# Two fp16 convolutions retiled by column parity, channel and four rows, and ScalarE's normalise step moved in the frequency layer

## The chip, the cores and the metric

One core of one Trainium2 chip. The metric is the device time of one execution in microseconds (us), the median of the runs.

## The reference

Input x is (32, 16, 256, 256) in fp32: 32 images, 16 channels. Four layers, each `x = x + conv(gn(x))`, where `gn` is a group norm with 8 groups of two channels and no learned scale:

```
...
x = x + _L0_conv_ref(_gn(x), L0_conv_weight, L0_conv_attn_w1, ...)   # 3x3, zero pad, weights mixed per image
x = x + _L1_conv_ref(_gn(x), L1_conv_weight)                         # 3x3, circular, written with FFTs
x = x + _L2_conv_ref(_gn(x), L2_conv_w_real, L2_conv_w_imag, ...)    # rfft, complex 3x3 conv on the spectrum, irfft
x = x + _L3_conv_ref(_gn(x), L3_conv_weight_int8, ...)               # 3x3 on inputs quantised to 8 bits
```

In the first layer each image's weights are a softmax mix of four sets, from the image's channel means. Results are fp32.

## The kernel before

The layers run one after the other in `network`, each in its own block, with the images between them in device memory (`x1`, `x2`, `x3`), and `group_parameters` (some 10 us) between layers.

**Both convolutions** are one function, `convolution` (`c0` and, with `circular`, `c1`). The 128 partitions are 16 channels times 8 rows of the image; the free dimension is 32 such blocks of rows (`NB`) and 256 columns. A step k handles `CB` = 4 blocks, 1024 columns, in two PSUM banks of 512; 8 steps make an image, and one run of the loop body two images. ScalarE's `high` writes the normalised input as fp16 (`xp`, part 0), VectorE's `low` the rest (part 1). SyncE and ScalarE copy the first and last rows of blocks to `hp` (`copy_halo`), where the neighbouring block needs them. TensorE's `conv` computes a bank with 12 matmuls: for each of three column shifts high x high, high x low and low x high weights over `xp`, then three over `hp`, whose 96 partitions hold all three products. VectorE's `results` adds the input and takes statistics; ScalarE's `store` writes the result. In `c0`, VectorE's `mix_experts` mixes four sets of 768 weight columns (`acc`), ScalarE's `high_weights` and GpSimd's `low_weights` split them. In `c1`, `row_sums` projects the rows on three waves, in 12 matmuls a step on 64 output columns, alternating between the halves of the array, and `carry` moves the projections through the weights once an image. The frequency layer needs them for the image's upper and lower edge.

Each engine runs its own written-out order: `steps` calls `step` for k = 0, 1, ..., and `stage(fn, u, k, lag, ...)` calls fn for step k - lag. Order between engines is by semaphores (`wait_ge`, `then_inc`); `hold` is a wait in an instruction of its own.

**The frequency layer** (`frequency_layer`) works on pairs of 8-row blocks, 16 to an image, 512 in all. ScalarE: `normalise` (L1243) writes `fl_xn`; GpSimd's `fold` (L1283) adds and subtracts the mirrored columns to `fl_sd`; ScalarE's `high` (L1199) and GpSimd's `low_part` (L1289) split that into `fl_xp`; SyncE transposes it by DMA to `fl_xt`. TensorE: `transform` (L1109, 24 matmuls in halves), `mixing` (L1124, 48), `inverse` (L1139 to L1143, 14). ScalarE (L1204, L1211) and VectorE (L1316) split what comes out, `fl_z` and `fl_yt`. In one step k, ScalarE runs `high(k)`, `normalise(k + 2)`, `spectra(k - 2)`, `mixed(k - 3)`, `store(k - 5)`. TensorE runs `transform(k - 2)`, which needs `fl_z` of the pair before to be taken out of PSUM, `mixing(k - 3)` and `inverse(k - 4)`.

**The last layer** (`quantised_convolution`) is a convolution tiled as before, with 6 matmuls a bank of 512 columns (L1593, L1597).

## Time and profile before

| what | value |
| --- | --- |
| time, median of 3 runs | 6747.09 us (6745.23 to 6748.85) |
| profiled execution | 6749.51 us, span 6747.7 us |
| TensorE busy (matmuls) | 6135.5 us, 91% |
| VectorE busy | 5123.9 us, 76% |
| ScalarE busy | 3628.9 us, 54% |
| GpSimd busy | 1528.0 us, 23% |
| mean granted TensorE clock | 0.969 |
| matmuls | 63602 |

A profile is one execution. PE is TensorE's matmuls, PEld its weight loads, DVE VectorE, ACT ScalarE, POOL GpSimd, SPq and ACTq the queues on which SyncE and ScalarE issue DMAs. Matmuls are pipelined, so where one group follows another the start of the next is the better end of the first. L516 is line 516 of the kernel.

### The profile page before, as it was taken

The numbers are of one execution on the slowest core, as the hardware profiler recorded it, in microseconds if no ns is written. First come the engines' busy times: TensorE is split into PE (matmuls) and PEld (weight loads), VectorE is DVE, ScalarE is ACT, GpSimd is POOL, SyncE is SP. The second block draws the span as 40 slices with busy tenths as digits, with TensorE's granted clock in tenths as the row PEclk, the third lists the DMA queues.
The fourth block names the chain that finished last, engine by engine and source line by source line (L and its number), as shares of the span: only waits on it lengthen the run. The fifth ranks groups of instructions, "written<-read, shape, count | busy, mean of one in ns | idle before, by whom it ended". The sixth has DMA issues, their size and how long they took to land. (4 is left out here: it accounts for less than half of the span.)

```text
span 6747.7 us, 181498 instructions
## 1 busy us (share of the span) xinstructions
PE 6135.5 (91%) x63602; PEld 3846.9 (57%) x63602; DVE 5123.9 (76%) x8004; ACT 3628.9 (54%) x5338; POOL 1528.0 (23%) x1692
## 2 busy tenths in 40 slices
PE   5999999996999999999089999999999999969998
PEld 2444444442444444444078888888888888833333
DVE  5999899995666666655768777787878788878888
ACT  5666666643444444443145555555555555558888
POOL 2000000001000000000345555455555555500000
PEclk9999999998999999999589999999999999989999
DMA  5666666654666666664067777787777787879999
GB/s 176 222 215 219 222 217 214 221 187 156 204 201 198 202 203 198 200 201 164 2 153 167 160 160 161 159 166 156 168 158 163 159 169 164 170 251 369 371 371 347
DMA packets 1011933, 1342.99 MB, mean 199 GB/s; under 512 B 652781, under 2 KB 658159, under 8 KB 1010927
## 3 DMA queue, kind: packets, MB, share of 16 engines
q1 hardware_dynamic: 861806, 897.60, 49.7%
q10 hardware_dynamic: 149504, 437.14, 20.0%
q8 instruction: 385, 6.31, 0.4%
q14 instruction: 238, 1.94, 0.1%
HBM read 543.31 MB, written 536.87 MB: 160 GB/s over the span
## 5 line engine op out<-in xcount | busy, mean ns | idle before, releaser
L516 PE MATMUL c_ps<-c_xp,c_wt 128*128 128x512 f16 (+1 forms) x9216 | 2182.1, 382 | 143.6 <-DMA c_hp<-c_xp 74.0
L516 PEld LDWEIGHTS c_ps<-c_xp,c_wt 128*128 128x128 f16 x9216 | 894.1, 98 | 1241.3 <-issue 184.0
L1124 PE MATMUL fl_pm<-mix,fl_z 128*128 128x128 f16 (+1 forms) x24576 | 1150.0, 207 | 2.0 <-issue 2.0
L1124 PEld LDWEIGHTS fl_pm<-mix,fl_z 128*128 128x128 f16 x24576 | 1094.8, 99 | 59.2 <-issue 15.9
L760 DVE SCALAR_TENSOR_TENSOR c_ys<-c_ps,c_xs 128x512 f32<-128x512 f32 x1024 | 684.2, 686 | 536.0 <-PE c_ps L524 535.1
L524 PE MATMUL c_ps<-c_hp,c_wt 96*128 96x512 f16 (+1 forms) x3072 | 843.3, 383 | 0.0
L1139 PE MATMUL fl_pi<-fl_idft,fl_yt 128*128 128x256 f16 x6144 | 813.5, 273 | 0.0
L1289 POOL TENSOR_TENSOR fl_xp<-fl_sd,fl_xp 128x512 f16<-128x512 f32 x512 | 594.7, 1162 | 912.9 <-ACT fl_xp L1199 912.0
L1283 POOL TENSOR_TENSOR fl_sd<-fl_xn 128x256 f32<-128x256 f32 x1024 | 724.6, 729 | 302.6 <-ACT fl_xn L1243 232.1
L742 DVE TENSOR_TENSOR c_xp<-c_xf,c_xp 128x1024 f16<-128x1024 f32 x512 | 624.7, 1220 | 181.8 <-ACT c_xp L606 131.9
L766 DVE BATCH_NORM_STATS2 c_stats<-c_ys 128x6 f32<-128x512 f32 x1024 | 653.4, 680 | 0.0
L603 ACT ACTIVATE c_xf<-c_xs,par 128x1024 f32<-128x1024 f32 x256 | 317.8, 1241 | 532.0 <-DVE c_ys L760 249.4
L1139 PEld LDWEIGHTS fl_pi<-fl_idft,fl_yt 128*128 128x128 f16 x6144 | 566.7, 98 | 59.1 <-DVE fl_yt L1316 0.2
L1243 ACT ACTIVATE fl_xn<-fl_xs,pars 128x512 f32<-128x512 f32 x512 | 413.9, 809 | 296.1 <-DMA fl_xs<-x 282.9
L1211 ACT ACTIVATE fl_yt<-fl_pm 128x512 f16<-128x512 f32 x512 | 304.8, 595 | 465.8 <-PE fl_pm L1124 465.2
L1109 PE MATMUL fl_pd<-fl_dft,fl_xt 128*64 128x129 f16 x12288 | 452.9, 223 | 93.4 <-DVE fl_z L1316 46.7
L1316 DVE SCALAR_TENSOR_TENSOR fl_z<-fl_pd,fl_z 128x516 f16<-128x516 f32 x512 | 353.9, 691 | 212.6 <-ACT fl_z L1204 194.3
L1316 DVE SCALAR_TENSOR_TENSOR fl_yt<-fl_pm,fl_yt 128x512 f16<-128x512 f32 x512 | 353.1, 690 | 204.9 <-ACT fl_yt L1211 200.4
L1593 PE MATMUL qc_ps<-qc_xq,base3h 128*128 128x510 bf16 (+1 forms) x1536 | 418.8, 382 | 91.6 <-DMA qc_hq<-qc_xq 74.7
L1199 ACT ACTIVATE fl_xp<-fl_sd 128x512 f16<-128x512 f32 x512 | 321.4, 628 | 316.7 <-issue 163.8
L1109 PEld LDWEIGHTS fl_pd<-fl_dft,fl_xt 128*64 128x64 f16 x12288 | 370.1, 110 | 208.7 <-issue 160.2
L524 PEld LDWEIGHTS c_ps<-c_hp,c_wt 96*128 96x128 f16 x3072 | 280.4, 98 | 362.6 <-issue 60.7
(169 smaller groups left out, 7395.1 us busy)
## 6 DMA issues: line engine op xcount, KB each, us to landing
x<-c_ys ACTq DMA_DIRECT2D x512, 512.0 KB, 3.9
c_xs<-in_x SPq DMA_DIRECT2D x256, 512.0 KB, 4.2
c_xs<-x SPq DMA_DIRECT2D x256, 512.0 KB, 4.1
fl_xs<-x SPq DMA_DIRECT2D x1024, 128.0 KB, 3.0
x<-fl_ys ACTq DMA_DIRECT2D x512, 256.0 KB, 3.9
qc_xs<-x SPq DMA_DIRECT2D x256, 512.0 KB, 5.5
out<-qc_ys SPq DMA_DIRECT2D x256, 512.0 KB, 4.6
c_hp<-c_xp SPq DMA_DIRECT2D x1024, 32.5 KB, 2.4
```

The source lines that it names most:

```text
L516: nc.tensor.matmul(ps[i % BANKS][:, :, to], wt[:, we, w, :], xp[:, d, slot, 2 * j:2 * j + 2, frm], start=s == 1 and n == 0, stop=False)
L524: last = nc.tensor.matmul(ps[i % BANKS][:, :, to], wt[0:96, we, 3 + s, :], hp[0:96, e, at:at + 2, frm], start=False, stop=s == 2)
L742: last = nc.vector.tensor_tensor(xp[:, 1, slot, :, data], xf[:, k % 2], xp[:, 0, slot, :, data], ALU.subtract)
L760: nc.vector.scalar_tensor_tensor(out=out, in0=ps[(2 * k + j) % BANKS][:], scalar=1.0 / (XSCALE * WSCALE), in1=xs[:, x_slot(e, q), 2 * j:2 ...
L766: nc.vector.bn_stats(stats[:, e, 2 * p + j, :], ys[:, slot, 2 * j:2 * j + 2, :]).then_inc(stats_done, 1)
L1109: last = nc.tensor.matmul(ps_d[64 * ri:64 * ri + 64, b, NK * h:NK * h + NK], xt[:, k % 2, d, b, ri, 64 * h:64 * h + 64], dft16[:, w, ri, : ...
L1124: last = nc.tensor.matmul(bank[:, i0:i1, h, :], z[:, k % 2, d, b, h, shift:shift + 128], mix[:, w, g, 64 * c0:64 * c1], start=shift == 1 a ...
L1139: nc.tensor.matmul(to, yt[:, k % 2, d, b, i, :], idft16[:, w, i, :], start=i == 0 and n == 0, stop=False)
L1283: last = nc.gpsimd.tensor_tensor(sd[:, k % 2, :, f], xn[:, k % 2, :, 0:128], xn[:, k % 2, :, 255:127:-1], op)
L1289: nc.gpsimd.tensor_tensor(xp[:, k % 2, 1], sd[:, k % 2], xp[:, k % 2, 0], ALU.subtract).then_inc(x_low, 1)
L1316: return nc.vector.scalar_tensor_tensor(out=parts[1], in0=src, scalar=scale, in1=parts[0], op0=ALU.mult, op1=ALU.subtract)
L1593: nc.tensor.matmul(to_ps[:, :, to], wq[:, 0, s, :], xq[:, q, 2 * j:2 * j + 2, frm], start=s == 1, stop=False)
```

## The change

Layout of both fp16 convolutions: the 128 partitions are now 2 column parities x 16 channels x 4 rows, with the even columns of the image on the first 64 and the odd ones on the last 64; the free dimension is 64 blocks of four rows and 128 columns. A step is 8 blocks of 128 columns, again two banks of 512. The neighbour columns of an output are then: for both parities the column of the other parity at the same index (in the same full-width matmul), and for the even ones the odd column before, for the odd ones the even column behind. These are done in halves: 64 output columns of the array each, with inputs shifted one way or the other. A bank is 3 full and 6 half matmuls over `xp`, 2 full and 4 half ones over `hp`, which now has 128 partitions (high and low part). Halo copies are four of 32 rows a step, all from SyncE. The mixed weights have 512 columns instead of 768. `row_sums` are full-width: 24 matmuls of 128 columns a step. `c1` stores each step in two DMAs, one a parity, so that `x2` lies as (image, 64, block, parity, column), and the frequency layer reads it with channels and 8 rows on the partitions as before, columns by parity; its tables are permuted to fit. The last convolution and its output keep that column order and do the two side shifts in two matmuls each. The host permutes the input and output. In the frequency layer, ScalarE's `normalise` moves behind `mixed`. In `kernel`, `by_blocks` makes the new weight tables.

```diff
...
 def convolution(...)
-    PITCH, DATA = (W + 4, 2) if circular else (W, 0)
+    NB, CB, W, BANK = 64, 8, 128, 4
+    PITCH, DATA = W + 4, 2
...
+    here, before, behind = [slice(DATA + s, DATA + s + W) for s in (0, -1, 1)]
...
-        def copy_halo(dma, e, q, side, first, n, to, j):
+        def copy_halo(dma, e, q, side, first, n, to, part):
 
-            at, part = 32 * j + 16 * side, j % 2
-            dma.dma_start(hp[at:at + 16, e, to:to + n].rearrange("p b w -> p (b w)"),
-                          xp[slice(0 if side else R - 1, 128, R), part, p_slot(e, q), first:first + n]
+            at = 64 * part + 32 * side
+            dma.dma_start(hp[at:at + 32, e, to:to + n].rearrange("p b w -> p (b w)"),
+                          xp[slice(0 if side else 3, 128, 4), part, p_slot(e, q), first:first + n]
...
             def row_sums(e, p):
-                for pair in range(2):
+                for b in range(CB):
                     for n, (w, d) in enumerate(((0, 0), (0, 1), (1, 0))):
-                        for half in range(2):
-                            b = 2 * pair + half
-                            last = nc.tensor.matmul(ps_sum[e][64 * half:64 * half + 64, 0:W],
-                                                    rowf[:, CB * order[p] + b, w, :],
+                        last = nc.tensor.matmul(ps_sum[e][:, 0:W], rowf[:, CB * order[p] + b, w, :],
+                                                xp[:, d, p_slot(e, order[p]), b, here],
...
-                    for s in (1, 0, 2):
-                        to, frm = columns[s]
-                        for n, (w, d) in enumerate(((s, 0), (s, 1), (6 + s, 0))):
-                            nc.tensor.matmul(ps[i % BANKS][:, :, to], wt[:, we, w, :],
-                                             xp[:, d, slot, 2 * j:2 * j + 2, frm],
-                                             start=s == 1 and n == 0, stop=False)
+                    bank, blocks = ps[i % BANKS], slice(BANK * j, BANK * j + BANK)
+                    at = CB * q + BANK * j + 1
+                    for w, d in ((0, 0), (0, 1), (1, 0)):
+                        nc.tensor.matmul(bank[:], wt[:, we, w, 0, :], xp[:, d, slot, blocks, here],
+                                         start=w == 0 and d == 0, stop=False)
+                    for w, d in ((0, 0), (0, 1), (1, 0)):
+                        for half, column in enumerate((before, behind)):
+                            nc.tensor.matmul(bank[64 * half:64 * half + 64], wt[:, we, w, 1, 64 * half:64 * half + 64],
+                                             xp[:, d, slot, blocks, column], start=False, stop=False)
                     if circular and j == 1:
                         row_sums(e, p)
...
+                    for w in range(2):
+                        nc.tensor.matmul(bank[:], wt[:, we, w, 2, :], hp[:, e, at:at + BANK, here],
+                                         start=False, stop=False)
+                    for w in range(2):
+                        for half, column in enumerate((before, behind)):
+                            last = nc.tensor.matmul(bank[64 * half:64 * half + 64],
+                                                    wt[:, we, w, 3, 64 * half:64 * half + 64],
+                                                    hp[:, e, at:at + BANK, column], start=False, stop=w == 1)
...
-                act.dma_start(y[u * 2 + k // NQ, :, CB * q:CB * q + CB, :], ys[:, slot]).then_inc(stored[slot], 16)
+                if circular:
+                    for parity in range(2):
+                        act.dma_start(y[t, :, blocks, parity], ys[64 * parity:64 * parity + 64, slot]
+                                      ).then_inc(stored[slot], 16)
...
-                stage(upper_halos, u, k, 0, first, TWO)
...
 def frequency_layer(...)
-                    sp.dma_start(xs[64 * h:64 * h + 64, k % XS].rearrange("p b w -> p (b w)"),
-                                 xv[t, h, :, :, 2 * W * k:2 * W * (k + 1)]).then_inc(loaded[k % XS], 16)
+                    sp.dma_start(xs[64 * h:64 * h + 64, k % XS],
+                                 xv[t, h, :, 2 * k:2 * k + 2]).then_inc(loaded[k % XS], 16)
...
                 stage(each(high), u, k, 0, first, N)
+                stage(each(spectra), u, k, 2, first, N)
+                edge_part(u, k, first, last, 1)
+                stage(each(mixed), u, k, 3, first, N)
+                edge_part(u, k, first, last, 2)
                 if k + 2 < N:
                     each(normalise)(u, k + 2)
...
-                stage(each(spectra), u, k, 2, first, N)
-                edge_part(u, k, first, last, 1)
-                stage(each(mixed), u, k, 3, first, N)
-                edge_part(u, k, first, last, 2)
                 stage(each(store), u, k, 5, first, N)
...
 def quantised_convolution(...)
-    columns = [(slice(1, W), slice(0, W - 1)), (slice(0, W), slice(0, W)), (slice(0, W - 1), slice(1, W))]
+    E = W // 2
+    columns = [(1, slice(0, W), slice(0, W)), (0, slice(E, W), slice(0, E)), (0, slice(1, E), slice(E, W - 1)),
+               (2, slice(0, E), slice(E, W)), (2, slice(E, W - 1), slice(1, E))]
```

The order in which TensorE gets the matmuls of one step (two banks) of the second convolution, before (`c_xp` the rows, `c_hp` the halos, `c_psu` the row sums; output partitions x columns):

```order
L516 MATMUL c_ps<-c_xp,c_wt 128x512 x9
L524 MATMUL c_ps<-c_hp,c_wt 128x512 x3
L516 MATMUL c_ps<-c_xp,c_wt 128x512 x9
L460 MATMUL c_psu<-c_xp,c_rowf 64x256 x12
L524 MATMUL c_ps<-c_hp,c_wt 128x512 x3
```

and now:

```order
L511 MATMUL c_ps<-c_xp,c_wt 128x512 x3
L515 MATMUL c_ps<-c_xp,c_wt 64x512 x6
L520 MATMUL c_ps<-c_hp,c_wt 128x512 x2
L524 MATMUL c_ps<-c_hp,c_wt 64x512 x4
L511 MATMUL c_ps<-c_xp,c_wt 128x512 x3
L515 MATMUL c_ps<-c_xp,c_wt 64x512 x6
L456 MATMUL c_psu<-c_xp,c_rowf 128x128 x24
L520 MATMUL c_ps<-c_hp,c_wt 128x512 x2
L524 MATMUL c_ps<-c_hp,c_wt 64x512 x4
```

Each bank now goes from full width to halves twice; the row sums stand between halves and full-width matmuls. The first convolution has the same order without the row sums.

ScalarE in the loop of the frequency layer, one step with a store, before:

```order
L1199 ACTIVATE fl_xp<-fl_sd 128x512
L1243 ACTIVATE fl_xn<-fl_xs,pars 128x512
L1204 ACTIVATE fl_z<-fl_pd 128x4x129
L1211 ACTIVATE fl_yt<-fl_pm 128x512
L1217 REGISTER_ALU
```

and now:

```order
L1207 ACTIVATE fl_xp<-fl_sd 128x512
L1210 REGISTER_ALU
L1212 ACTIVATE fl_z<-fl_pd 128x4x129
L1219 ACTIVATE fl_yt<-fl_pm 128x512
L156 ISA
L1251 ACTIVATE fl_xn<-fl_xs,pars 128x512
```

The normalise step (`fl_xn`) has moved from ahead of `fl_z` to behind `fl_yt`; the index of the pair that it works on is the same.

## Rows read from the trace of the kernel before

**Rows 1.** Busy us (instructions) of engines by stage; then clock, DMA share, GB/s

```profile
60.00:1530.00 1470.00, 1384.54 (x6330) 615.01 (x6330) 1314.47 (x2061) 888.65 (x1372) 82.89 (x126) 0.99 0.66 212
1580.00:3190.00 1610.00, 1598.74 (x9556) 765.57 (x9557) 971.69 (x1590) 702.60 (x857) 0.00 (x0) 0.99 0.61 198
3400.00:5920.00 2520.00, 2427.09 (x44528) 2167.45 (x44525) 2004.66 (x3220) 1308.37 (x2259) 1308.50 (x1526) 0.99 0.78 162
5920.00:6747.00 827.00, 706.01 (x3100) 286.76 (x3098) 666.74 (x814) 670.23 (x770) 14.61 (x1) 0.97 0.94 347
```

**Rows 2.** TensorE's timeline, second convolution (start us, us until the modelled end)

```profile
2800.90 2.12 PE L516 MATMUL c_ps<-c_xp,c_wt 128*128 128x512 f16 x9
2802.85 0.82 PE L524 MATMUL c_ps<-c_hp,c_wt 96*128 96x512 f16 x3
2803.51 2.12 PE L516 MATMUL c_ps<-c_xp,c_wt 128*128 128x512 f16 x9
2805.55 0.85 PE L460 MATMUL c_psu<-c_xp,c_rowf 128*64 128x256 f16 x12
2806.34 0.83 PE L524 MATMUL c_ps<-c_hp,c_wt 96*128 96x512 f16 x3
...
2831.40 0.32 PE L481 MATMUL c_psm<-c_centre,c_projected 128*128 x2
...
2832.67 2.12 PE L516 MATMUL c_ps<-c_xp,c_wt 128*128 128x512 f16 x9
```

**Rows 3.** TensorE's timeline, frequency layer

```profile
4201.50 0.27 PE L1143 MATMUL fl_pi<-fl_cpq,fl_adds 128*128 128x256 f16 x1
4201.71 0.88 PE L1109 MATMUL fl_pd<-fl_dft,fl_xt 128*64 128x129 f16 x24
4202.52 2.21 PE L1124 MATMUL fl_pm<-mix,fl_z 128*128 128x128 f16 x48
4204.57 0.82 PE L1139 MATMUL fl_pi<-fl_idft,fl_yt 128*128 128x256 f16 x6
4205.22 0.27 PE L1142 MATMUL fl_pi<-fl_first,fl_first_row 128*128 128x256 f16 x1
```

**Rows 4.** TensorE's timeline, first convolution

```profile
1398.47 3.33 PE L516 MATMUL c_ps<-c_xp,c_wt 128*128 128x512 f16 x9 [2.87 <-POOL c_wt L428]
...
1443.93 2.12 PE L516 MATMUL c_ps<-c_xp,c_wt 128*128 128x512 f16 x9 [1.11 <-POOL c_wt L428]
```

**Rows 5.** First convolution: VectorE's groups by line, and one line of waits

```profile
L760 DVE SCALAR_TENSOR_TENSOR c_ys<-c_ps,c_xs 128x512 f32<-128x512 f32 x512 | 332.0, 684 | 25.7 <-PE c_ps L524 24.7
...
L724 DVE SCALAR_TENSOR_TENSOR c_acc<-c_taps,c_att,c_acc 128x768 f32<-128x768 f32 x93 | 94.8, 1019 | 3.3
L721 DVE TENSOR_SCALAR c_acc<-c_taps,c_att 128x768 f32<-128x768 f32 x31 | 19.2, 620 | 1.1
...
PE c_ps L516 <- POOL c_wt L428: 69.7, 31, 3.3
```

**Rows 6.** Timeline of all engines, start of the second convolution

```profile
1559.08 5.83 DVE L805 SCALAR_TENSOR_TENSOR c_centre<-c_own,c_deviation,c_moved 128x48 f32<-128x48 f32 x32
1572.96 0.84 ACT L563 ACTIVATE c_wt<-c_acc 128x768 f16<-128x768 f32 x1 [32.95 <-POOL c_xp L419]
```

**Rows 7.** Frequency layer: timeline of all engines, and two groups by line

```profile
4207.27 1.17 POOL L1289 TENSOR_TENSOR fl_xp<-fl_sd,fl_xp 128x512 f16<-128x512 f32 x1 [2.34 <-ACT fl_xp L1199]
...
4210.03 1.91 SPq L1079 DMA_TRANSPOSE fl_xt<-fl_xp  x1
...
4212.71 0.81 ACT L1243 ACTIVATE fl_xn<-fl_xs,pars 128x512 f32<-128x512 f32 x1 [0.90 <-DMA fl_xs<-x]
...
L1109 PE MATMUL fl_pd<-fl_dft,fl_xt 128*64 128x129 f16 x12270 | 451.9, 223 | 90.9 <-DVE fl_z L1316 46.7 <-issue 22.8 <-DMA fl_xt<-fl_xp 19.8
L1243 ACT ACTIVATE fl_xn<-fl_xs,pars 128x512 f32<-128x512 f32 x508 | 410.8, 809 | 295.1 <-DMA fl_xs<-x 282.9 <-POOL fl_sd L1283 10.0 <-issue 0.5
```

**Rows 8.** Timeline of TensorE's weight loads, second convolution

```profile
2805.55 0.58 PEld L460 LDWEIGHTS c_psu<-c_xp,c_rowf 128*64 128x64 f16 x12 [0.43 <-issue]
```

More of the change, by code:

```diff
@@ L398, in halos @@
                 for side, first, n, to in halo_rows(q):
-                    for j in range(2):
-                        copy_halo(sp, e, q, side, first, n, to, j)
+                    for part in range(2):
+                        copy_halo(sp, e, q, side, first, n, to, part)
             def step(u, k, first, last):
@@ L619, in store @@
                 act.wait_ge(evac, at * 2 + 2 + OUT)
-                act.dma_start(y[u * 2 + k // NQ, :, CB * q:CB * q + CB, :], ys[:, slot]).then_inc(stored[slot], 16)
+                t, blocks = u * 2 + k // NQ, slice(CB * q, CB * q + CB)
+                if circular:
+                    for parity in range(2):
+                        act.dma_start(y[t, :, blocks, parity], ys[64 * parity:64 * parity + 64, slot]
+                                      ).then_inc(stored[slot], 16)
+                else:
+                    act.dma_start(y[t, :, blocks], ys[:, slot]).then_inc(stored[slot], 16)
             def keep_sums(u, k):
@@ L1660, in banded, with by_blocks @@
         return full.reshape(128, n * 6 * 128)
+    def by_blocks(w):
+        n = w.shape[0]
+        taps = np.transpose(w, (2, 0, 4, 1, 3))
+        full = np.zeros((128, n, 4, 128), np.float32)
+        rows = full.reshape(2, C, 4, n, 4, 2, C, 4)
+        halo = full.reshape(2, 2, 2, C, n, 4, 2, C, 4)
+        for parity in range(2):
+            for dx in range(3):
+                frm = parity + dx - 1
+                kind = 0 if frm in (0, 1) else 1
+                for r in range(4):
+                    for dy in range(3):
+                        if 0 <= r + dy - 1 < 4:
+                            rows[frm % 2, :, r + dy - 1, :, kind, parity, :, r] = taps[:, :, dx, :, dy]
+                        else:
+                            halo[:, dy // 2, frm % 2, :, :, 2 + kind, parity, :, r] = taps[:, :, dx, :, dy]
+        return full.reshape(128, n * 4 * 128)
     arrays = {
[L1662 to L1663 removed]
+        "x": np.transpose(np.reshape(x, (T, C, 2 * NB, 4, W // 2, 2)), (0, 5, 1, 3, 2, 4)
+                          ).reshape(T, 128, 2 * NB, W // 2),
+        "k0": by_blocks(np.asarray(L0_conv_weight)),
+        "k1": by_blocks(np.asarray(L1_conv_weight)[None, :, :, ::-1, ::-1]),
         "k1s": np.tile(np.pad(np.tile(np.transpose(np.asarray(L1_conv_weight)[:, :, ::-1, ::-1], (1, 2, 3, 0)
                                                    ).reshape(C, 144), (3, 1)), ((0, 16), (0, 0))), (2, 1)),
[L1666 removed]
+        "w1": np.tile(np.repeat(np.transpose(L0_conv_attn_w1), 4, axis=0), (2, 1)), "b1": np.reshape(L0_conv_attn_b1, (4, 1)),
         "w2": np.concatenate([np.transpose(L0_conv_attn_w2), np.reshape(L0_conv_attn_b2, (1, 4))]),
@@ L1683 @@
     r = run_bass_kernel_spmd(nc, [feeds], core_ids=[0])
-    blocks = np.reshape(r.results[0]["out"], (T, C, R, NB, W))
-    return np.transpose(blocks, (0, 1, 3, 2, 4)).reshape(T, C, H, W)
+    blocks = np.reshape(r.results[0]["out"], (T, C, R, NB, 2, W // 2))
+    return np.transpose(blocks, (0, 1, 3, 2, 5, 4)).reshape(T, C, H, W)
```

143 lines of the change are left out of this document (65 added, 78 removed).

## Prediction

> **What bounds the kernel now.** I read the page's totals first (TensorE busy for 91% of the span), then busy time by stage, then in each stage the timeline of TensorE, the waits and the groups by line. The totals are an average; the windows [rows 1] say by stage who is full. First convolution: TensorE 1384.5 of 1470 us, VectorE 1314.5, both nearly full. Second: TensorE 1598.7 of 1610, nothing else near. Frequency layer: TensorE 2427.1 of 2520. Last convolution: DMA 0.94 busy, TensorE 706 of 827.
>
> Second convolution [rows 2]: nine matmuls over the rows take 1.95 us (2800.90 to 2802.85), three over the halos 0.66, so 0.217 us each; nobody is waited for. Twelve row sums, in six pairs on the two array halves, take 0.79 us (2805.55 to 2806.34). The same 256 columns at full width cost 0.108 each in the frequency layer [rows 3] (six in 0.65, 4204.57 to 4205.22). Six times 0.108 is 0.65, so a pair costs as much as one full matmul: **the two halves do run at once**. But the matmuls ahead of the row sums take 2.04 instead of 1.95, and the sums take 0.79 instead of 0.65. So going into halves and back costs 0.09 + 0.14 = **0.23 us**. The frequency layer shows the way in too: 0.21 from a full matmul to the first half one (4201.50 to 4201.71), where 0.11 is the matmul itself.
>
> First convolution: one image takes 45.46 us (1398.47 to 1443.93) [rows 4], though 16 banks at 2.60 are 41.6; TensorE stands 2.87 and 1.11 us for new weights. The cause is VectorE: in the whole stage it waited for TensorE only 24.7 us [rows 5], in 32 images. Weights are late because VectorE, full of other work, mixes them late.
>
> **The change, part by part.**
>
> *One bank of 512 results.* Before: 12 matmuls, 12 x 0.217 = 2.60. After: 3 full, 3 pairs, 2 full, 2 pairs: ten slots, 2.17, plus two trips into halves and back, 2 x 0.23 = 0.46: **2.63**. The two slots saved are eaten by the trips. The trip was seen around 256 columns and around the 129 of the transform; with 512 it isn't shown, so I bound one trip by 0 (halves and full matmuls share a bank here, the row sums had their own) and 0.28 (the dearer direction both ways), and take 0.23, the sum of what was seen. The Trainium skill (TensorE: Matmul & The Clock Gate, "Measured speedup vs the span model") adds about 4 ns for each further tile of a pack: five pairs would add 0.02 us to a bank, 10 us to the second convolution, by an estimate from that page. In the six row-sum pairs no such addition shows beside the 0.14.
>
> *Row sums.* Before 12 halves of 256 columns (0.65 of streaming); now 24 full matmuls of 128 columns, between halves and full ones where a change of width is due anyway. In the frequency layer 48 matmuls, half with 128 and half with 64 columns, take 2.05 us [rows 3]. Half of 0.108 is 0.054, so I take 0.055 for 128 columns: 24 x 0.055 = 1.32. Bounds: 0.043 (the mean of the 48) and 0.058 (what is left for each if 64 columns take a quarter of 0.108): 1.03 and 1.39, that is -74 and +18 us in the stage.
>
> *Second convolution.* A step of two banks was 6.10 us (2800.90 to 2806.34, and 0.66 for the last halo group). Now 2 x 2.63 + 1.32 = 6.58: +0.48, times 256 steps = +123. The carry product falls from 12 to 8 instructions; 12 take 1.27 (2831.40 to 2832.67) [rows 2], so 8 take 0.85: -0.42 x 32 = -13. Together **+110**. All of it is on the path, as TensorE waits for nothing there. VectorE has 971.7 of 1610 [rows 1], ScalarE 702.6.
>
> *Stores of the second convolution and loads of the frequency layer.* The store becomes two DMAs in pieces of 512 B instead of 4 KB; the load's pieces halve to 1 KB. The cover is the DMA share [rows 1]: 0.61 in the second convolution, of which stores are under half. If such pieces took twice the time per byte, it would be 0.9, still under the 0.94 of the last stage; and four output slots give a store 24 us. Cost 0; with the cover gone VectorE would wait for a slot, and TensorE for VectorE. In the frequency layer the share is 0.78, and loads are ready later if it rises; the bound below holds that. Halo copies: four of 32 rows from SyncE and none from ScalarE, instead of four and two of 16 rows. They are due four steps later: 0.
>
> *Start of the second convolution.* The row-sum table grows from 1 MB to 4.2 MB. At the stages' 198 to 347 GB/s [rows 1] that is 9 to 16 us more before three engines may start. ScalarE starts only at 1572.96, after GpSimd's clearing [rows 6], and hides it. VectorE's 32 products for the row sums, twice as wide now, end at 1564.91; some 11 us later they still end about when VectorE's first half is due, 3 us after ScalarE's start: +2, between 0 and +12.
>
> *First convolution.* TensorE: 16 x 0.03 more an image, under its wait. VectorE: the mixed weights shrink from 768 to 512 columns; the four operations are 0.620 + 3 x 1.019 [rows 5]. From the slope between 48 columns (5.83/32 = 0.18) [rows 6] and 768, 512 cost 0.72, and the first about 0.48: 1.04 us less an image. ScalarE's and GpSimd's part in the weights shrinks too, but that only shortens TensorE's wait; VectorE is late next. So 32 x 1.04 = **-33**. Bounds 0 and -80: the latter is the whole wait for weights, 69.7 [rows 5], and a share of what TensorE loses after the long ones (nine matmuls in 3.33 instead of 2.12) [rows 4].
>
> *ScalarE in the frequency layer.* Its loop was xp, xn, z, yt (the high half for the transpose, normalise, spectra, mixed); now it is xp, z, yt, xn. In [rows 7] xn waits 0.90 us for its load and runs 0.81, and z can follow only then. In the stage xn waited 282.9 us for loads, and TensorE's transform 90.9, of it 46.7 for VectorE's half of z, which comes after ScalarE's. Moved last, xn stands behind a result of TensorE, by which time its load has landed, and z starts earlier by the wait and 0.81. I take the 46.7 whole: **-47**. What is late next is the transpose. xn now runs just ahead of the next xp, and GpSimd folds it before it makes that xp's low half, in program order, so the low half comes later by the fold: 1308.5 us of work [rows 1] are 2.56 for each of 512 pairs of rows, less 1.17 for the low half [rows 7], 1.4 us. It had 1.6 us to spare: done at 4208.44, its transpose issued at 4210.03 [rows 7], behind two loads on SyncE's queue. Bounds: -91 (all of the 90.9) and +20 (the 19.8 spent on transposes doubled, and nothing of z's won).
>
> *Last convolution and weights of the frequency layer.* Six matmuls of a bank become ten with the same columns; 0.217 + 4 x 0.108 against 3 x 0.217: no difference, under a DMA share of 0.94. The host's permutation isn't timed.
>
> **Sum.** +110 + 2 - 33 - 47 = +32 us. The profiled execution took 6749.51 us, 2.4 above the median; 6781.5 against it, 6779 against the median of 6747.1. A difference of 0.2% (13.5 us) is about what can be told.
>
> **Rivals.**
>
> *A, faster: the trip is cheap.* With a bank shared by both widths, the array may pass from one to the other without standing. With x for the two trips of a bank, the second convolution changes by 256 x (2x - 0.44) - 13. At x = 0 that is -126; with the other three terms -204: **6543**. It decides from x = 0.40 down, where the total is zero; 0.46 is my value. For it: the row sums changed the bank too. Against: both places show the same 0.09 going in, whatever streams. Chance 0.12.
>
> *B, faster: the other stages give all.* First convolution -80, frequency layer -91, second +110, start +2: -59, **6688**. For: each of these waits is in the trace. Against: VectorE is full in the one, and 22.8 of the 90.9 in the other are put down to issue, which no order of ScalarE mends. Chance 0.14.
>
> *C, slower: weight loads don't hide.* Each pair needs two loads of 64 columns; twelve took 0.58 us [rows 8], 0.097 for two. Exposed at each pair: 5 x 0.097 x 512 = +248 in the second convolution; in the first 16 x (0.485 + 0.03) = 8.2 us an image, less the 2 us that TensorE now stands for weights, +200. With +110, +2 and -47 it is +513, **7260**. Against: those twelve passed beside the matmuls, whose pace [rows 2] had no room for them. The Trainium skill (TensorE: Matmul & The Clock Gate, "The mechanism") says that a load overlaps matmuls in flight only where the row group differs, which pairs on column halves don't give; the trace disagrees, by those 0.58 us. Chance 0.04.
>
> *D, slower: nothing is given back.* First convolution 0, frequency +20, second +110, start +2: +132, **6879**. For: late transposes already cost 19.8 us [rows 7]. Chance 0.10.
>
> That the change does not do what it says is excluded by the order of instructions, which shows pairs and the moved xn.
>
> **Numbers.** The forecast has 0.60, its own range 6740 to 6820 (first convolution 0 to -50, frequency -75 to 0). Faster by over 0.2%: A, B and 0.05 of the forecast, 0.31. Within: 0.14. Slower: 0.55. The range, 6690 to 6860, leaves out A and C, most of D and a little of B.
>
> **What would show it.** Second convolution: a bank of 2.6 us with gaps of 0.09 into each group of halves, 1.3 us of row sums, the stage some 110 us longer. First: image period near 44.4, weights' wait under 1 us. Frequency: TensorE's wait for z near zero, ScalarE's wait of xn for loads mostly gone. Wrong it would be if a bank takes under 2.55 us, if pairs take longer than 0.22, or if the transform waits for transposes more than 60 us.

## The result and the profile after

The changed kernel takes 6879.31 us (median of 4 runs, 6874.06 to 6890.51) against 6747.97 for the kernel before beside it: ratio 1.0196, 95% interval 1.0178 to 1.0214. It is **slower by 2.0%** (1.8 to 2.1). The forecast was 6779, and its range ended at 6860. The time of rival D, 6879, agrees only by accident: nothing of its mechanism happened, as the stages show. They are marked off by the starts of TensorE's first and last matmul in each, from its timeline:

| | before, us | after, us | difference | forecast |
|---|---|---|---|---|
| first convolution | 1453.9 | 1394.0 | -60 | -33 |
| gap to the second | 62.5 | 67.5 | +5 | +2 |
| second convolution | 1603.9 | 1829.4 | **+225.5** | **+110** |
| gap to the frequency layer | 203.5 | 206.6 | +3 | 0 |
| frequency layer | 2523.3 | 2477.6 | -46 | -47 |
| the rest, last convolution among it | 820 | 824.6 | +4.6 | 0 |

Their sum is +132, as is the difference of the two spans (6879.7 and 6747.7). The table compares two executions. The same stage in other kernels of this document that don't touch it gives the scatter: 1450.4 to 1453.9 us for the first convolution before and 1389.5 to 1397.7 after; 1603.0 to 1604.0 and 1829.4 to 1836.6 for the second; 2502.4 to 2523.3 and 2474.1 to 2492.8 for the frequency layer; 819.6 to 820.9 for the last row with the old layout of the images (823.6 with the normalise moved) and 821.2 to 825.8 with the new one. So the +4.6 is hardly more than scatter, and the -46 is known to some 20 us only.

Busy time by stage after the change, with the columns of [rows 1]:

```profile
60.00:1470.00 1410.00, 1377.37 (x7866) 387.71 (x7866) 1267.07 (x2061) 864.70 (x1372) 61.03 (x94) 1.00 0.69 235
1540.00:3365.00 1825.00, 1763.24 (x14053) 746.34 (x14051) 968.61 (x1583) 688.87 (x842) 0.00 (x0) 0.97 0.64 184
3572.00:6050.00 2478.00, 2420.87 (x44564) 2161.69 (x44562) 2004.01 (x3223) 1308.62 (x2260) 1293.61 (x1528) 0.99 0.82 165
6050.00:6880.00 830.00, 708.83 (x5128) 486.18 (x5128) 664.77 (x811) 670.33 (x770) 14.61 (x1) 0.97 0.94 345
```

In the second convolution TensorE was busy for all but 11 of 1610 us before [rows 1]; now it is idle for 62 of 1825, and the mean clock is 0.97 and not 0.99. That is new, and it doesn't come from the matmuls' own pace. TensorE's timeline there, to be held against [rows 2]:

```profile
2023.89 0.82 PE L511 MATMUL c_ps<-c_xp,c_wt 128*128 128x512 f16 x3
2024.64 0.85 PE L515 MATMUL c_ps<-c_xp,c_wt 128*64 128x512 f16 x6
2025.43 0.60 PE L520 MATMUL c_ps<-c_hp,c_wt 128*128 128x512 f16 x2
2025.96 0.63 PE L524 MATMUL c_ps<-c_hp,c_wt 128*64 128x512 f16 x4
2026.52 0.82 PE L511 MATMUL c_ps<-c_xp,c_wt 128*128 128x512 f16 x3
2027.28 0.85 PE L515 MATMUL c_ps<-c_xp,c_wt 128*64 128x512 f16 x6
2028.06 1.53 PE L456 MATMUL c_psu<-c_xp,c_rowf 128*128 128x128 f16 x24
2029.42 0.59 PE L520 MATMUL c_ps<-c_hp,c_wt 128*128 128x512 f16 x2
2029.94 0.63 PE L524 MATMUL c_ps<-c_hp,c_wt 128*64 128x512 f16 x4
2030.50 0.42 PE L474 MATMUL c_psm<-c_centre,c_projected 128*128 x2
...
2034.93 1.46 PE L511 MATMUL c_ps<-c_xp,c_wt 128*128 128x512 f16 x3 [3.33 <-issue]
2036.31 1.06 PE L515 MATMUL c_ps<-c_xp,c_wt 128*64 128x512 f16 x3
2038.79 1.06 PE L515 MATMUL c_ps<-c_xp,c_wt 128*64 128x512 f16 x3 [1.41 <-issue]
2039.78 1.03 PE L520 MATMUL c_ps<-c_hp,c_wt 128*128 128x512 f16 x2
2040.75 1.06 PE L524 MATMUL c_ps<-c_hp,c_wt 128*64 128x512 f16 x4
2041.74 1.46 PE L511 MATMUL c_ps<-c_xp,c_wt 128*128 128x512 f16 x3
...
2092.95 0.42 PE L474 MATMUL c_psm<-c_centre,c_projected 128*128 x2
...
2093.88 0.81 PE L511 MATMUL c_ps<-c_xp,c_wt 128*128 128x512 f16 x3
```

A bank takes 2.63 us (2023.89 to 2026.52), a step of two banks and the row sums 6.61 (2023.89 to 2030.50), where 2.63 and 6.58 were forecast. But at 2034.93 TensorE has stood 3.33 us, and at 2038.79 another 1.41, with nothing awaited that the profile shows; and the first bank after it takes 6.81 us (2034.93 to 2041.74). Three matmuls that took 0.75 us (2023.89 to 2024.64) take 1.38 there (2034.93 to 2036.31). The windows around it, with the columns of [rows 1], show why: with the standing, the granted clock fell from its full level (2.4 GHz) to half (1.2), and it is back from 2044 on:

```profile
2028.00:2032.00 4.00, 3.60 (x40) 2.58 (x38) 1.39 (x3) 0.18 (x1) 0.00 (x0) 1.00 0.72 223
2032.00:2036.00 4.00, 1.07 (x3) 0.28 (x3) 0.90 (x2) 3.20 (x5) 0.00 (x0) 0.70 0.77 211
2036.00:2040.00 4.00, 2.59 (x8) 0.49 (x8) 0.95 (x2) 2.14 (x3) 0.00 (x0) 0.50 0.37 113
2040.00:2044.00 4.00, 4.00 (x15) 0.82 (x13) 0.69 (x1) 0.00 (x0) 0.00 (x0) 0.52 0.05 17
2044.00:2048.00 4.00, 4.00 (x43) 2.07 (x39) 1.22 (x3) 0.00 (x0) 0.00 (x0) 1.00 0.00 0
```

It comes once in two images, where TensorE's loop over the stage jumps back: 14 times from 1600 to 3300 us, as its waits show (in all, times, longest):

```profile
PE c_ps L511 <- issue: 41.8, 14, 3.8
PE c_ps L515 <- issue: 20.0, 14, 2.2
```

Between 1600 and 3180 us the queue that fetches instructions moved 8 packets before (first line, kernel before) and 131 after (second line): packets, MB, share of the queues' time.

```profile
q8 instruction: 8, 0.13, 0.0%
```

```profile
q8 instruction: 131, 2.15, 0.6%
```

The first convolution has no such stop. Its groups of VectorE and one line of waits, against [rows 5]:

```profile
L760 DVE SCALAR_TENSOR_TENSOR c_ys<-c_ps,c_xs 128x512 f32<-128x512 f32 x512 | 328.9, 682 | 12.5 <-PE c_ps L524 12.4
L738 DVE TENSOR_SCALAR c_xf<-c_xs,c_cur 128x1024 f32<-128x1024 f32 x255 | 204.0, 800 | 5.9 <-issue 5.8
L724 DVE SCALAR_TENSOR_TENSOR c_acc<-c_taps,c_att,c_acc 128x512 f32<-128x512 f32 x93 | 69.9, 752 | 3.3
L721 DVE TENSOR_SCALAR c_acc<-c_taps,c_att 128x512 f32<-128x512 f32 x31 | 15.1, 486 | 1.1
...
PE c_ps L511 <- POOL c_wt L425: 14.9, 18, 1.6
```

Mixing is 0.93 us shorter per image (3 x 0.267 + 0.134); xf, 862 ns before, takes 800; and TensorE waits 14.9 us for weights instead of 69.7. In the frequency layer two groups answer to [rows 7]:

```profile
L1117 PE MATMUL fl_pd<-fl_dft,fl_xt 128*64 128x129 f16 x12288 | 451.6, 223 | 58.5 <-DMA fl_xt<-fl_xp 28.3 <-issue 17.9 <-DVE fl_z L1324 8.2
...
L1251 ACT ACTIVATE fl_xn<-fl_xs,pars 128x512 f32<-128x512 f32 x508 | 408.9, 805 | 2.4 <-issue 1.3 <-DMA fl_xs<-x 1.1
```

The normalise's wait for loads went from 282.9 to 1.1 us, TensorE's for z from 46.7 to 8.2; transposes cost 28.3 instead of 22.3 (the window of [rows 7] begins behind the layer's first transform and its wait of 2.5, hence the 19.8 there). TensorE's idle time in the layer, 2523 less 2430.1 us busy before and 2478 less 2420.9 after, fell by 36 us, and its busy time by 9.

### The profile page after: what moved, and what is told of

It reads as the page before. It is cut to its first block and busy times, and to the rows that moved or that the text cites. A ratio compares the mean times of both kernels' runs of the same rounds, so it can differ in the third digit from the quotient of the medians.

```text
span 6879.7 us, 197155 instructions
## 1 busy us (share of the span) xinstructions
PE 6287.2 (91%) x71666; PEld 3791.3 (55%) x71666; DVE 5084.2 (74%) x8011; ACT 3604.6 (52%) x5338; POOL 1490.4 (22%) x1659
## 5 line engine op out<-in xcount | busy, mean ns | idle before, releaser
L511 PE MATMUL c_ps<-c_xp,c_wt 128*128 128x512 f16 x3072 | 853.1, 386 | 135.2 <-DMA c_hp<-c_xp 78.0
L515 PE MATMUL c_ps<-c_xp,c_wt 128*64 128x512 f16 x6144 | 889.3, 395 | 20.0 <-issue 20.0
L524 PE MATMUL c_ps<-c_hp,c_wt 128*64 128x512 f16 x4096 | 650.9, 398 | 0.0
L520 PE MATMUL c_ps<-c_hp,c_wt 128*128 128x512 f16 x2048 | 624.2, 386 | 0.0
L515 PEld LDWEIGHTS c_ps<-c_xp,c_wt 128*64 128x64 f16 x6144 | 262.0, 109 | 581.9 <-issue 475.4
L511 PEld LDWEIGHTS c_ps<-c_xp,c_wt 128*128 128x128 f16 x3072 | 221.7, 99 | 652.7 <-issue 517.3
L1117 PE MATMUL fl_pd<-fl_dft,fl_xt 128*64 128x129 f16 x12288 | 451.6, 223 | 58.5 <-DMA fl_xt<-fl_xp 28.3
L1602 PE MATMUL qc_ps<-qc_xq,base3h 128*128 128x256 bf16 (+2 forms) x2560 | 421.3, 295 | 90.5 <-DMA qc_hq<-qc_xq 79.9
L995 POOL TENSOR_TENSOR mix<-fw_total,mix 128x1536 f32 x16 | 51.6, 3227 | 1978.6 <-ACT mix L986 1978.6
L573 ACT ACTIVATE c_spare<-c_xs 128x1024 bf16<-128x1024 f32 x256 | 269.7, 1053 | 390.1 <-DMA c_xs<-in_x 369.3
```

The source lines that it names most:

```text
L511: nc.tensor.matmul(bank[:], wt[:, we, w, 0, :], xp[:, d, slot, blocks, here], start=w == 0 and d == 0, stop=False)
L515: nc.tensor.matmul(bank[64 * half:64 * half + 64], wt[:, we, w, 1, 64 * half:64 * half + 64], xp[:, d, slot, blocks, column], start=False, ...
L520: nc.tensor.matmul(bank[:], wt[:, we, w, 2, :], hp[:, e, at:at + BANK, here], start=False, stop=False)
L524: last = nc.tensor.matmul(bank[64 * half:64 * half + 64], wt[:, we, w, 3, 64 * half:64 * half + 64], hp[:, e, at:at + BANK, column], start ...
L1602: nc.tensor.matmul(to_ps[:, :, to], wq[:, 0, s, :], xq[:, q, 2 * j:2 * j + 2, frm], start=n == 0, stop=False)
```

## The experiments

Two theories of the second convolution's missing 115 us (225.5 less the forecast's 110) stood against each other. **F:** each of the 14 jumps back costs some 8 us, because the loop's body has become too long for the code to be there when TensorE jumps. One turn, two images, was 32 banks x 12 + 16 x 12 row sums + 2 x 12 carry products = 600 matmuls; now it is 32 x 15 + 16 x 24 + 2 x 8 = 880, each with a weight load (16 turns, x14053 in the window above). **L:** the column halves cost more than their timeline shows. Kernels given with no interval ran once. Beside them the kernel before took 6759.6 us (longer body, fewer row sums, one trip, the normalise put back for the first time), 6752.2 (longer body in the kernel before, more mixing, more on GpSimd, first faster version) or 6751.5 (smaller weights).

**A longer loop body, fewer jumps** (changed kernel; TensorE, second convolution):

```diff
-            with pe.Fori(0, T // 2 - 1) as u:
-                body(u, False)
+            turns_ = 3 if circular else 1
+            with pe.Fori(0, (T // 2 - 1) // turns_) as v:
+                for i in range(turns_):
+                    body(v * turns_ + i, False)
```

> The changed kernel, but TensorE's loop over the second convolution is written out three times as long (5 turns of 6 images instead of 15 of 2); the same work in the same order. Theory F (instruction fetch): the second convolution's body on TensorE grew from some 1250 to some 1880 instructions and is fetched anew at every turn; each jump back costs 3.3 to 5 us of standing and a slow clock after it, 7.6 us together. With 5 jumps instead of 15 the stage falls from 1829 to about 1829 - 10 x 7.6 = 1753 us, the whole to about 6803, and TensorE's waits for issue in the stage from 61.8 us to about 20. Rival L: the standing comes every two images from something else there (the carry product, halo copies, the outputs' DMAs), then 15 stalls remain and the time stays 6879 within 13 us.

6810.7 us. The stage took 1750.5, 79 less than the changed kernel's for 10 jumps less: **7.9 us a jump**, and 14 x 7.9 = 110 of the missing 115 (8.6 a jump if the longest of the stage's untouched times, 1836.6, is taken). TensorE still stands 15.7 us at the 4 jumps left, 3.9 each. L fails: the halves are all still there.

**The row sums without their low parts** (8 matmuls a step for 24; the products of the low parts of taps and data are left out of the sums):

```diff
-                    for n, (w, d) in enumerate(((0, 0), (0, 1), (1, 0))):
+                    for n, (w, d) in enumerate(((0, 0),)):
```

> The changed kernel with only the high x high product in the row sums of the second convolution (8 matmuls a step instead of 24; the two low-part products are left out of the computation). 16 x 0.055 x 256 = 225 us of streaming go in any case. Theory F: TensorE's loop body falls by 512 to about 1370 instructions, near the size of before, where nothing was fetched in the loop; the stalls go too, 115 us more: whole 6540 us, second convolution near 1490. If the body is still too long for the buffer: 6655 with a stall every two images. Rival L: 6655, stalls as before.

6557.2 us. The stage took 1494.3, no stop at the jumps was left, and the instruction queue moved 5 packets from 1600 to 3000 us. By the forecast's price 16 x 0.055 x 256 = 225 us go with the matmuls; 335 went. The other 110 are the 14 jumps again. (By the timelines a bank with its row sums went from 3.98 us, 2026.52 to 2030.50, to 3.09, 2003.74 to 2006.83: 228 us for 256 steps, which leaves 107.) A turn has 880 - 256 = 624 matmuls here. So bodies of 600 and 624 show no stop, and one of 880 does. What lies between the matmuls and the stop, the instructions fetched, is read from the queue: 131, 5 and 8 packets go with 880, 624 and 600.

**The same loop edit in the kernel before:**

> The kernel before with one edit: TensorE's loop over the second convolution is written three times as long, so that it jumps back 4 times and not 14; its instructions and their order stay. Theory F (a loop body of TensorE that is too long has its instructions fetched again at each jump back, with some 4 us of standing and some 4 us at the half clock behind it, some 7.9 us in all by the run with the longer loop and the changed kernel): the body before, some 1,250 instructions, showed no such stall, the one three times as long should show 4, so the stage is 20 to 35 us longer, and the whole 6,768 to 6,782 against 6,748. Rival L (the changed kernel's stage is slower by its column halves alone): nothing changes, 6,748.

The stage took 1619.7 us against 1603.9, +15.8, where the kernels that leave it alone agree within 1 us, and the stops are there, 4 of them, in the kernel that has no column halves in its banks. TensorE's timeline at one, and the sum of the stops:

```profile
1928.20 3.80 PE L516 MATMUL c_ps<-c_xp,c_wt 128*128 128x512 f16 x9 [2.23 <-issue]
```

```profile
PE c_ps L516 <- issue: 9.0, 4, 2.5
```

**The mechanism is confirmed, the number missed:** 4.0 us a jump, not 5 to 9. There is one standing of 2.2 us here, and not 3.3 and 1.4. The whole took 6739.9 and not 6768 or more: the untouched frequency layer was 2502.4 long and not 2523.3, with 2417 us of TensorE's work in it for 2429. Why I don't know. From here on, a difference of under 20 us in that layer between two executions is taken for nothing.

**One trip per bank** (changed kernel; all full-width matmuls, row sums, all halves):

```diff
-                    for w, d in ((0, 0), (0, 1), (1, 0)):
-                        for half, column in enumerate((before, behind)):
...
-                    if circular and j == 1:
-                        row_sums(e, p)
                     for w in range(2):
                         nc.tensor.matmul(bank[:], wt[:, we, w, 2, :], hp[:, e, at:at + BANK, here],
                                          start=False, stop=False)
+                    if circular and j == 1:
+                        row_sums(e, p)
+                    for w, d in ((0, 0), (0, 1), (1, 0)):
+                        for half, column in enumerate((before, behind)):
...
```

> The changed kernel with each bank of both convolutions in the order 5 full matmuls, (row sums), 5 pairs of halves, so that the array changes its width once and back in a bank instead of twice. If a trip costs 0.23 us whatever streams: a bank takes 2.40 instead of 2.63 us, the second convolution falls by 512 x 0.23 = 118 us to about 1711; the first by little, 0 to 15 us, since VectorE sets its pace (its image period stays near 43.5). Whole 6750 to 6762; the stall at each turn of the loop stays (same number of instructions). Rival V: the first convolution is bound by TensorE after all, then it falls by up to 118 us too, whole near 6645. Rival A of the prediction (the trip is nearly free) would leave all at 6879.

6723.8 us, below the kernel before. TensorE's timeline, one step:

```profile
2000.04 0.82 PE L511 MATMUL c_ps<-c_xp,c_wt 128*128 128x512 f16 x3
2000.70 0.59 PE L514 MATMUL c_ps<-c_hp,c_wt 128*128 128x512 f16 x2
2001.13 1.51 PE L456 MATMUL c_psu<-c_xp,c_rowf 128*128 128x128 f16 x24
2002.58 0.85 PE L520 MATMUL c_ps<-c_xp,c_wt 128*64 128x512 f16 x6
2003.26 0.61 PE L524 MATMUL c_ps<-c_hp,c_wt 128*64 128x512 f16 x4
2003.80 0.82 PE L511 MATMUL c_ps<-c_xp,c_wt 128*128 128x512 f16 x3
...
2006.20 0.82 PE L511 MATMUL c_ps<-c_xp,c_wt 128*128 128x512 f16 x3
```

The bank at 2003.80 takes 2.40, the changed kernel's 2.63: a trip is 0.23 us, with 512 columns and in a shared bank too. The step is 0.45 shorter, 115 us in the stage; it fell by 146, to 1683.1, and the whole is below the 6750 expected. The other 31 I put down to cheaper stops: TensorE stood 44.1 us at the 14 jumps, where the changed kernel has 61.8, which is 18 of the 31; the rest would be clock, and was not measured apart. In the first convolution 32 x 16 x 0.23 = 118 us less of TensorE's work gave only 8 (1385.9 us), within the scatter. The work became waiting: TensorE's waits for weights grew from 14.9 to 55.8 us, and its small product ahead of the mixing waited 37.5 for VectorE (`c_wide`), which it had not done.

**The normalise put back, and moved alone.** In the changed kernel back before the spectra (once, then in four runs), and in the kernel before to the end of the step:

```diff
                 stage(each(high), u, k, 0, first, N)
-                if k + 2 < N:
-                    each(normalise)(u, k + 2)
-                elif not last:
-                    each(normalise)(u + 1, k + 2 - N)
                 stage(each(spectra), u, k, 2, first, N)
                 edge_part(u, k, first, last, 1)
                 stage(each(mixed), u, k, 3, first, N)
                 edge_part(u, k, first, last, 2)
+                if k + 2 < N:
+                    each(normalise)(u, k + 2)
+                elif not last:
+                    each(normalise)(u + 1, k + 2 - N)
```

> The changed kernel with ScalarE's normalise step put back ahead of the spectra. The prediction gave the move 47 us; the frequency layer measured 2478 us against 2523 before, 46 less. If the move is the cause: frequency layer 2523 +- 10, whole about 6925, TensorE's wait for z back from 8 to about 47 us, ScalarE's wait of normalise for loads from 1 to about 280 us. Rival: the new reading order or the finer loads brought it, then the layer stays near 2478.

> The kernel before with one edit: in the frequency layer ScalarE normalises last in its step, as in the changed kernel. Theory N (TensorE waits less for z, and not more for transposes): the stage is 30 to 46 us shorter, its ratio to the kernel before 0.9932 to 0.9955, and TensorE's wait for VectorE's half of z falls from 46.7 to under 10 us. Rival O (the move gives something only because both convolutions deliver and take the data in another form): under 10 us, over 0.9985.

> The changed kernel with the normalise put back before the spectra, timed this time: single looks at one and the same frequency layer differ by up to 20 us between runs. The changed kernel's ratio to the one before is 1.0196; by theory N this one is 30 to 46 us slower than that, 1.0240 to 1.0264. By rival O it stays under 1.0210.

Put back once, it gave 6927.1 us and a frequency layer of 2520.0. In four runs, putting it back makes the ratio to the kernel before 1.0266 (1.0250 to 1.0281), 0.0070 above the changed kernel's: 47 us, just above what was expected (1.0264). Moved alone, the ratio is **0.9931** (0.9916 to 0.9947), 6704.1 us, 47 less (36 to 57 by the interval), just below what was expected; the layer took 2475.6. TensorE's waits in it (kernel before with the move):

```profile
PE fl_pd L1109 <- issue: 23.7, 6, 5.1
...
PE fl_pd L1109 <- DMA fl_xt<-fl_xp: 15.3, 24, 2.0
PE fl_pd L1109 <- DVE fl_z L1316: 10.7, 14, 1.8
```

The wait for z ends at 10.7 us instead of 46.7, just above the 10 expected; the wait for transposes didn't grow (19.8 in [rows 7]). So this part of the change is worth some 47 us with and without the rest of it, and rival O fails.

**The first convolution.** Three runs: more mixing for VectorE, more weights for GpSimd (both in the changed kernel), and the kernel before with its weights' work cut (two of the tiles' parts keep stale columns):

```diff
+                if not circular:
+                    for n in range(2):
+                        nc.vector.tensor_scalar(spare_w[:, n], taps[:, n], att[:, n:n + 1], None, ALU.mult)
```

```diff
+                if not circular:
+                    nc.gpsimd.tensor_tensor(spare_w[:], acc[:], wt[:, e, 0].rearrange("p s m -> p (s m)"),
+                                            ALU.subtract)
```

```diff
-                    nc.vector.scalar_tensor_tensor(out=acc[:], in0=taps[:, n], scalar=att[:, n:n + 1], in1=acc[:],
+                    nc.vector.scalar_tensor_tensor(out=acc[:, 0:512], in0=taps[:, n, 0:512], scalar=att[:, n:n + 1],
+                                                   in1=acc[:, 0:512],
...
-                nc.gpsimd.tensor_tensor(halo_low, acc[64:96, 384:768], halo_low, ALU.subtract)
+                few = 384 if circular else 8
+                nc.gpsimd.tensor_tensor(halo_low[:, 0:few], acc[64:96, 384:384 + few], halo_low[:, 0:few],
+                                        ALU.subtract)
```

> The changed kernel, and in the first convolution VectorE multiplies two experts' taps by their weights once more per sample into a spare buffer (two instructions of 128x512, 0.49 us each in the trace after, 0.97 us a sample). Theory D (VectorE sets the image's period in that stage, so that the 0.93 us that its mixing became shorter per sample went wholly to the time): the first convolution is 28 to 34 us longer, 1,424 against 1,394, and the whole 6,907 to 6,915. Rival T (TensorE set it before, and the gain came from its shorter work): VectorE has slack by now, and it is longer by less than 10 us.

> The changed kernel, and in the first convolution GpSimd computes the low parts of the weights once more per sample into a spare buffer, ahead of the real ones (128x512, 1.16 us). Theory P (VectorE's writing of xf, 128x1024, was slower before because GpSimd's second instruction on the weights ran beside it: 1.29 us where it met it, 0.80 elsewhere): the real and spare instructions now reach under one or two of the eight xf of a sample, the group's mean goes from 0.80 back to 0.86 or more, and the first convolution is 10 to 25 us longer, its share on the path of the weights apart. Rival (xf became quicker because its buffers lie elsewhere): the mean stays at 0.80, and the stage is longer by less than 5 us.

> The kernel before, with its own tiles of the convolution, but in the first convolution the three additions of the mixing of weights take 512 of the 768 columns, and GpSimd's second instruction on the weights takes 8 of the 384; the columns left out keep what stood in them. Theory W (the first convolution became shorter by the smaller weights alone: less for VectorE to mix, and no second GpSimd instruction beside its xf): xf falls from 0.863 to 0.80 us, and the stage from 1,454 to 1,395 to 1,415. Rival S (the shape of the matmuls or the halos has a share of more than half in the 60 us): the stage stays over 1,425.

More mixing: 6898.8 us, the stage 1409.5, +15.5 for 29.9 of work, between the theories: in the changed kernel about half of what VectorE does more reaches the time. It shows in TensorE's waits, of which one for VectorE's `c_wide` is new: 16.0 us, 29 times. Twice the weights on GpSimd: 6909.9 us, the stage 1409.0, +15.0. The group of xf (VectorE, most of the stage) has its mean back at 870 ns, as it was before the change:

```profile
L741 DVE TENSOR_SCALAR c_xf<-c_xs,c_cur 128x1024 f32<-128x1024 f32 x252 | 219.2, 870 | 5.9 <-issue 5.8
```

P holds: one xf in an image is slowed by GpSimd's instruction beside it. In the kernel before, the 31 xf that lie beside one take 1.30 us in the mean and the 225 others 0.80; here it is 1.36 for 31, and in the changed kernel none is beside one for longer than 0.02 us. Its 17.6 us of VectorE's time and the later weights aren't told apart by this run. The kernel before with less work on weights: 6693.5 us, 58 less than before in the same call, the stage 1406.0, **48 of the 60 us** (44 if the shortest untouched time, 1450.4, is taken), with the old tiles and matmuls. The same group there, and TensorE's wait for weights from 75 to 1400 us:

```profile
L740 DVE TENSOR_SCALAR c_xf<-c_xs,c_cur 128x1024 f32<-128x1024 f32 x240 | 192.1, 800 | 5.8 <-issue 5.8
```

```profile
PE c_ps L518 <- POOL c_wt L429: 38.2, 29, 1.9
```

W holds, for VectorE's and GpSimd's smaller work together; the run doesn't part them. The remaining 12 us, among them the shorter first product of the mixing (0.134 x 32 = 4) and ScalarE's shorter copy of the weights, were not taken apart.

**Two versions meant to beat both kernels.** In both, the first bank of a step ends with its halves and the second begins with them, so that a step has one trip in place of four; the row sums come behind the second bank's halves. TensorE's loop over the second convolution is written out, without a jump; in the second version its loop over the frequency layer too.

```diff
+                    if j == 0:
+                        full(True)
+                        last = halves(False)
+                    else:
+                        halves(True)
+                        if circular:
+                            row_sums(e, p)
+                        last = full(False)
...
-            with pe.Fori(0, T // 2 - 1) as u:
-                body(u, False)
+            for u in range(T // 2 - 1):
+                body(u, False)
```

> The changed kernel with two edits. One width trip for two banks: the first bank ends with its halves and the second begins with them, so a pair of banks costs 2 x 2.17 + 0.23 + 1.36 = 5.93 us and not 6.61. And TensorE's loop over the second convolution is written out straight, without a jump. By theory F the second convolution takes 256 x 5.93 = 1,518 and some 27 us around it, 1,545 against 1,829 after and 1,604 before; the first convolution gives nothing or up to 8 us; the whole is 6,560 to 6,600. By rival L (some cost of the halves that grows with their number) it is over 1,660 and the whole over 6,700.

> The changed kernel with one trip for two banks and TensorE's loop over the second convolution written out straight (6,607 in one look), and TensorE's loop over the frequency layer written out straight too. Each of the 7 turns of that loop showed a jump of 3.6 to 7.0 us in every trace. Theory F (the fetch behind a jump costs its own time and nearly as much at the half clock behind it): 30 to 55 us less, 6,550 to 6,577, ratio to the kernel before 0.970 to 0.975. Rival G (the jump is hidden there by other waits, or straight code brings waits for instructions of its own): 6,600 to 6,615, ratio 0.977 to 0.980.

The first: 6606.8 us, just above its range, the stage 1546.1 where 1545 was expected. TensorE's timeline over a step, and the stage's busy time:

```profile
2024.52 0.81 PE L512 MATMUL c_ps<-c_xp,c_wt 128*128 128x512 f16 x3
...
2030.45 0.81 PE L512 MATMUL c_ps<-c_xp,c_wt 128*128 128x512 f16 x3
```

```profile
1535.00:3081.00 1546.00, 1546.00 (x14071) 869.69 (x14072) 968.66 (x1586) 692.52 (x846) 0.00 (x0) 1.00 0.76 217
```

A step is 5.93, as worked out; TensorE is never idle, at a clock of 1.00, though the instruction queue moved 102 packets from 1600 to 3000 us. So fetching costs nothing in straight code: the jump does. The second: **6584.5 us, ratio 0.9755 (0.9742 to 0.9768)**, 2.5% faster than the kernel before. It lies between both expectations. The frequency layer took 2469.7 us where the first version's took 2486.7, no more than the scatter. TensorE's stops at its jumps (28.3 us in the first version, 6 of them, not 7) are gone, but waits for z and for transposes are there instead:

```profile
PE fl_pd L1135 <- DMA fl_xt<-fl_xp: 24.1, 29, 2.5
PE fl_pd L1135 <- DVE fl_z L1342: 23.7, 25, 5.1
PE fl_pd L1135 <- issue: 0.3, 1, 0.3
```

Five of the waits for z, 2.8 to 5.1 us, come where TensorE used to jump. VectorE and ScalarE keep their loops here, and stand there too, at the same turn of four images; VectorE ahead of its half of z (in all, times, longest):

```profile
DVE fl_z L1342 <- issue: 24.0, 6, 5.1
```

At 4227.27 VectorE has stood 5.10 us, at 4227.64 ScalarE 4.97, and at 4228.11 TensorE starts behind them. So what is left is the other engines' stops, each marked "issue" once a turn. That they too are jumps back, and what writing out those loops would give, no run shows.

## Why the prediction was wrong

- **The failed step is the sum of the second convolution**, "all of it is on the path, as TensorE waits for nothing there". The durations were right: bank 2.63, row sums 1.36 for 1.32, step 6.61 for 6.58, carry 0.93 (2092.95 to 2093.88) for 0.85. They make +0.51 x 256 = 131, less 0.34 x 32 = 11, so +120 for +110. What lay outside was the loop: a turn grew from 600 matmuls to 880, and the jump back, free before, costs 8 us 14 times, about 110. Three runs show it: fewer jumps, a shorter body, the same edit in the kernel before. The two add up to 230 where 225.5 were measured. The trace of before held the sign: in [rows 7] the transform has 22.8 us "issue". I took them for something that no order of ScalarE mends, and didn't ask what they were: the jumps of a loop of 64 x 86 = 5504 matmuls a turn (24, 48 and 14 for each of 64 pairs), 6 times, up to 5.1 us. Written out straight, that loop has them no more (0.3 us of issue). The Trainium skill (Runtime: NRT & Kernel Launch, "Instruction fetch mechanics") says that a taken branch to a target outside what is held makes the engine fetch before it can go on. The trace agrees, by those stops and 131 packets.
- **What follows from it, the price of a stop.** Only 4.4 of the 8 us are standing (61.8 us in 14 stops; 3.33 + 1.41 in the one shown); the rest is the half clock behind it, which the forecast had nowhere.
- **First convolution, -60 for -33.** The mechanism, VectorE's mixing, was right in kind and incomplete. GpSimd's second instruction on the weights left with the tiles, and with it 16 us of xf; the weights came sooner by it. The mis-sized half of the term is GpSimd's part, of which the prediction says "that only shortens TensorE's wait": 48 us come from the smaller weights in the old tiles, of which VectorE's mixing there is at most 26 (3 x 0.267 x 32).
- **Frequency layer, -46 for -47:** right in mechanism, as the move alone shows; that it comes out to 1 us is luck. The 46.7 were not given back whole: the wait for z fell by 38.5, transposes cost 6.0 more, issue 4.9 less, and 9 us came from shorter busy time, of which the prediction has nothing. The late low half was rightly seen and cheap. The 60 us of waits for transposes that would have shown the prediction wrong were far off.
- **Stores, loads and the start:** DMA's share is 0.64 and 0.82 for 0.61 and 0.78, and no wait for a slot appeared; the start cost 5 us for 2. Last convolution +4.6, with the rest, for 0, hardly more than scatter.
- **Rivals.** A fails by the trip, 0.23 us in a shared bank. C fails: six halves with six loads take 0.79 us (2024.64 to 2025.43), three slots and a trip's way back. What five pairs add beyond ten slots is 0.02 us a bank, as estimated and then left out: 1.10 (2027.45 to 2028.55 in the first faster version, halves on both sides) for 1.08 (2024.52 to 2025.60, five full ones). B had 80 and 91 us given back in the first convolution and the frequency layer; it was 60 and 46. D has the right number from a wrong sum: both stages gave back more than 100 us together, and the second took 225.

## What to carry to other kernels

Before costing an edit, count the instructions that one turn of each engine's loop holds before and after. If the trace of any loop shows a stop marked "issue" with the period of its turns, the same can come to yours as it grows; its price is the stop and the slow clock behind it. Writing out one engine's loop lays bare the stops of the others. And order a mix of full and half widths so that neighbours share a width across banks too: four trips a step (0.92 us) ate the four slots that the halves save (0.87), and with one trip the saving stands.

## What the runs showed of the hardware

- A jump back of TensorE was free with bodies of 600 and 624 matmuls (and as many weight loads) and cost 8 us with 880; written straight, the same code cost nothing. With three turns in one body the kernel before paid 4.0 us a jump, 2.2 of them standing, and the changed kernel stood 3.9. Between 624 and 880 nothing was tried.
- Passing from full width to column halves and back costs TensorE 0.23 us: with 512 columns in a shared bank, as here, and with 256 in a bank of their own [rows 2].
- VectorE's 0.80 us over 128x1024 f32 becomes 1.29 beside a GpSimd instruction: in the kernel before, GpSimd's at 1442.97 lies under the xf at 1443.13, and so it is in 31 images. The statistics (`c_stats`) keep their 0.68 beside one. The Trainium skill (GPSIMD Engine Reference, the row "SBUF interfaces") has it that GpSimd shares its interfaces with VectorE and contends with some kinds of its instructions. The trace agrees, by 0.80 and 1.29.
